# TensorE multiplies constants in more of its gaps: small model, ahead of the scan, first experts

### Which function is being tuned?

```python
x = x + deformable_conv(group_norm(x))          # stage 0: bilinear samples, 9 taps

# stage 1, the small model
y = group_norm(x) * gn_w + gn_b
y = mean over 2x2 pixels                        # 8 x 8 tokens of an image
y, gate = split(w_in @ y)                       # 32 + 32 channels
y = silu(depthwise_3x3(y))
rows, cols = bidir(y along rows), bidir(y along columns)
#   bidir: s = (1 - delta) * s + delta * v, forwards and backwards,
#   delta = sigmoid(wd @ y + bd), v = wv @ y + bv
y = w_out @ (0.5 * (rows + cols) * sigmoid(gate))
x = x + resize_bilinear(y, 16 x 16)

t = tokens(x)
t = t + mamba_forward(ln(t)) + mamba_backward(ln(t)) + ln(t)   # stage 2: 16 states each
t = t + experts_0(ln(t))     # logits, softmax, argmax, one of 8 experts, relu in between
t = t + conformer_block(ln(t))
t = t + experts_1(ln(t))
```

### What was edited?

TensorE's stream gets more constant multiplications: two before and two after the last turn back of stage 0, fifteen behind the statistics of the small model, seven while VectorE scans it, eleven instead of eight ahead of the tokens' first turn, eleven before the spread of the first state and four between its two halves, and fourteen and two ahead of the turns in the first experts. The helper `keep_busy` moves to the head of the stream, the wait for its constants moves ahead of its first use, and a wait for `m_z` goes ahead of the eleven at the scan because they write PD.

```diff
+            def keep_busy(bank, times):
+
+                for _ in range(times):
+                    pe.matmul(bank, cst("ones"), cst("member"), start=True, stop=True)
+
...
+            pe.wait_ge(sem("loaded_low2"), 16)
+            keep_busy(PB[:, 0:512], 2)
             turn_back(PAIRS - 1)
-
+            keep_busy(PB[:, 0:512], 2)
             pe.wait_ge(sem("x1"), PAIRS)
...
             last.then_inc(sem("stat_psum"), 1)
+            keep_busy(PB[:, 0:512], 15)
             pe.wait_ge(sem("l1_w"), 1)
...
+            keep_busy(PA[:, 512:1024], 7)
             pe.wait_ge(sem("sc_state"), 1)
...
-            pe.wait_ge(sem("loaded_low2"), 16)
-            for _ in range(8):
-                pe.matmul(PB[:, 512:1024], cst("ones"), cst("member"), start=True, stop=True)
+            keep_busy(PB[:, 512:1024], 11)
...
+            pe.wait_ge(sem("m_z"), 2)
+            keep_busy(PD[:, 0:512], 11)
             pe.wait_ge(sem("m_bc"), 1)
             pe.wait_ge(sem("m_dt"), 1)
...
                 if first:
+                    keep_busy(PD[:, 0:512], 4)
                     pe.wait_ge(sem("m_bc_first"), 2)
                     pe.wait_ge(sem("m_rest"), 2)
...
                 for h in range(2):
-                    if m == 1:
+                    if m == 0:
+                        keep_busy(PD[:, 0:512], (14, 2)[h])
+                    else:
                         keep_busy(PC[:, 0:512], (14, 10)[h])
                     turn_normed(h, P)
```

More of the change, by code:

```diff
@@ L1597, in turned_out @@
                 pe.wait_ge(sem("turned_out"), turns[0] - later)
-            def keep_busy(bank, times):
-                for _ in range(times):
-                    pe.matmul(bank, cst("ones"), cst("member"), start=True, stop=True)
             def turn_normed(h, cols):
```

### What does the profiler show before the change?

The page is one execution under the profiler, slowest core; times in us unless marked ns, Lnnn a source line. Parts: engine busy times, 40 slices in busy tenths (PEclk is TensorE's granted clock), DMA queues, the critical chain, the costliest instruction groups (busy, mean ns, idle before and its releaser), DMA issues.

```text
span 449.0 us, 5477 instructions
## 1 busy us (share of the span) xinstructions
PE 372.7 (83%) x1877; PEld 198.2 (44%) x1877; DVE 315.4 (70%) x683; ACT 185.4 (41%) x306; POOL 184.2 (41%) x130
## 2 busy tenths in 40 slices
PE   2889994895787767877879999987898798878994
PEld 1468873541232223333355444454565383534441
DVE  3485623569999989899975249867566899476275
ACT  3466444468765557566611001351653403611101
POOL 4575961005899999689853000130553000100000
PEclk9989996697799999999995999998799999979998
DMA  8700000000000000000000000000000000000001
GB/s 335 305 1 1 2 2 1 0 0 0 2 0 0 0 0 0 0 0 1 0 1 0 0 1 1 0 1 0 0 2 1 0 1 1 1 0 1 0 1 23
DMA packets 1464, 7.76 MB, mean 17 GB/s; under 512 B 288, under 2 KB 672, under 8 KB 928
## 3 DMA queue, kind: packets, MB, share of 16 engines
q1 hardware_dynamic: 1440, 7.45, 4.2%
HBM read 7.19 MB, written 0.26 MB: 17 GB/s over the span
## 4 chain that ended last, share of the span: by engine, by line
PE 27%; DVE 22%; ACT 4%; POOL 3%; issue 3%; DVEq 0%; POOLq 0%
PE psum_b L1514 4%; PE psum_a L1653 3%; PE psum_b L1653 3%; DVE ln_stats L873 3%; DVE room L1224 3%; POOL room L341 2%; PE psum_a L1591 2%; DVE ln_aff L1105 2%; DVE ln_mv L876 2%; ACT room L689 2%; DVE ln_mid L1098 2%; PE psum_c L1602 2%; DVE room L1080 2%; PE psum_d L1669 2%; PE psum_c L1669 2%
## 5 line engine op out<-in xcount | busy, mean ns | idle before, releaser
L341 POOL TENSOR_TENSOR room<-room 128x1024 f32<-128x1024 f32 x31 | 72.9, 2357 | 10.8 <-PE psum_b L1514 6.9
L1514 PE MATMUL psum_b<-room,pack_g 128*128 128x512 f32 x120 | 57.0, 599 | 7.3 <-POOL room L341 7.3
L1514 PEld LDWEIGHTS psum_b<-room,pack_g 128*128 128x128 f32 x120 | 22.0, 190 | 29.9 <-issue 18.1
L570 ACT ACTIVATE room<-room,m_a 128x1020 f32<-128x1020 f32 x28 | 31.9, 1139 | 6.5 <-DVE room L982 4.4
L272 POOL TENSOR_TENSOR room<-room 128x768 f32<-128x768 f32 x8 | 21.5, 2712 | 13.9 <-ACT room L458 5.6
L788 DVE TENSOR_TENSOR room<-room 128x1536 f32<-128x1536 f32 x8 | 22.4, 2852 | 3.2 <-PE psum_b L1321 3.2
L1602 PE MATMUL psum_c<-pack_low 128*128 128x512 bf16 x86 | 23.7, 426 | 0.0
L584 ACT ACTIVATE room<-psum_c 128x1024 f32<-128x1024 f32 x18 | 18.4, 1023 | 12.1 <-PE psum_c L1493 10.9
L426 ACT ACTIVATE ln_ve<-ln_mv,pack_gx 128x4 f32<-128x4 f32 x20 | 5.9, 297 | 41.2 <-DVE ln_mv L876 41.2
L413 POOL TENSOR_TENSOR room<-room,c_r 128x1024 f32<-128x1024 f32 x8 | 15.2, 1894 | 18.9 <-DVE c_r L1189 18.9
L578 ACT ACTIVATE room<-psum_c 128x1024 f32<-128x1024 f32 x14 | 14.3, 1024 | 19.6 <-PE psum_c L1487 19.6
(11 more groups left out here) (373 smaller groups left out, 872.7 us busy)
## 6 DMA issues: line engine op xcount, KB each, us to landing
pack_gc<-in_gc SPq DMA_DIRECT2D x1, 1593.0 KB, 13.7
pack_gm<-in_gm SPq DMA_DIRECT2D x1, 1196.0 KB, 10.4
pack_gm<-in_gm SPq DMA_DIRECT2D x1, 1192.0 KB, 16.1
pack_g<-in_g SPq DMA_DIRECT2D x1, 1151.5 KB, 6.4
pack_g<-in_g SPq DMA_DIRECT2D x1, 1012.0 KB, 8.1
pack_gx<-in_gx SPq DMA_DIRECT2D x1, 640.5 KB, 3.5
out<-room SPq DMA_DIRECT2D x2, 128.0 KB, 2.4
pack_low<-in_low SPq DMA_DIRECT2D x1, 224.0 KB, 8.1
```

The source lines that it names most:

```text
L341: pool.tensor_tensor(m_hc[:, k % 2], m_h[:, k % 2], m_cs[k], ALU.mult).then_inc(sem("m_hc"), 1)
L570: act.activation(m_da[:, d, k % 2].rearrange("p (b l) -> p b l", l=HW)[:, :, lo:hi], m_dt[:, d].rearrange("p (b l) -> p b l", l=HW)[:, :, ...
L1514: last = pe.matmul(PB[:, h * 512:(h + 1) * 512], ident, m_hc[:, slot, h * 512:(h + 1) * 512], start=first, stop=last_one, skip_group_check ...
```

### What were the times without the change?

| what | before |
|---|---|
| median of three runs | 449.6 us (446.74 to 454.42) |
| the profiled execution's own time | 450.94 us |
| its span in the trace | 449.0 us |
| mean granted TensorE clock of the span | 0.927 |
| TensorE matmul busy | 372.7 us (83%) |
| VectorE busy | 315.4 us (70%) |
| ScalarE / GpSimd busy | 185.4 / 184.2 us (41%) |
| granted clock, 65 to 70, 70 to 75, 75 to 80, 80 to 85, 85 to 90 us | 0.97, 0.50, 0.50, 0.50, 0.82 |
| granted clock, 100 to 105, 105 to 110, 110 to 115, 115 to 120 us | 1.00, 0.73, 0.50, 0.75 |
| granted clock, 225 to 230, 230 to 235, 235 to 245, 245 to 250 us | 1.00, 0.86, 0.50, 0.78 |
| constant multiplications, 8 from 83.92 us (lower clock most of the time) | 3.31 us |
| two bf16 matmuls of 512 columns in the scan (122.39 to 122.82 us) | 0.43 us apart from the next two |

### Faster or slower?

The kernel now needs 1.4% less time.

The kernel took 442.95 us (median; 441.0 to 445.63) against 451.4 us for the kernel before, measured beside it (446.74 to 454.42): a ratio of 0.9856, 95% interval 0.9814 to 0.9899. Ratios are estimated from the fast runs, so they are not the quotient of the two medians. The profiled execution took 444.6 us, its span is 442.7 us against 449.0, and the mean granted clock rose from 0.927 to 0.974.

What follows compares the result with a forecast made beforehand. It took TensorE's clock as the lever where real matmuls sit on the path: small model 3.1, ahead of the scan perhaps 0.2, first experts 3.5, in all 6.7 of 449.6 us; trimmed a little to 443.2 us, range 438.5 to 448.5.

Steps and rivals of the forecast that it cites:

- The forecast sum of 6.7 us: Whole kernel: the gains expected in the small model, ahead of the scan and in the first experts, 6.7 of 449.6 us.
- The small model's parts, 1.4 + 1.9 - 0.1: Small model: 1.4 us from twenty-four matmuls, about 1.9 from others on that chain, less about 0.1 for two constants.
- the delays named for a bad outcome: If the clock falls anyway: small model held up by 2.8, scan 1.4, first turn 3 us; time about 456 us.
- First experts, 3.5 us: One-hot eviction through first matmul pair: 2.1 us gained; half-speed constants and counts before it some 1.4 us more.
- Small model, 3.1 us: Small model: matmuls at the upper clock gain 3.1 us; fifteen constants, about 3.2 us, fit the 3.67 us gap.
- The 24 matmuls named first: Small model: twenty-four matmuls taking 2.92 us at the lower clock; 1.4 us to be had at the upper.
- the other matmuls: Small model: the remaining matmuls on that chain halve in the same way and give about 1.9 us.
- the danger that the prediction named: The clock falls all the same, constants take twice as long and hold up real work; time about 456 us.
- the four places it named: The 15, 7, 11 and 14 constants, each group taking twice as long if the clock falls all the same.
- The two constants ahead of the last turn back, 0.1 us: Before the last turn back: two added constants cost about 0.1 us.
- Ahead of the scan, nothing or 0.2 us gained: Ahead of the scan: VectorE reaches its first drive without a wait, GpSimd sets the pace behind; nothing, perhaps 0.2 us.

### Why was the prediction right, and which of its steps missed?

The main cause of the gain is TensorE's clock, in the small model and in the first experts, as forecast; with the scan's loss taken off, that is about half of the difference between the traces. In the stage from the scan's end to the second pair of expert matmuls the distance fell from 17.32 to 13.67 us, with the granted clock at 1.00 instead of 0.50. With the constants (the filler multiplications) of the first experts alone the kernel ran like the one before to within 0.01 us up to 231 us, was 3.66 us ahead behind that stage, and took 0.9858 of its time (0.979 to 0.9925). With the constants of the small model alone it took 0.9825 (0.9764 to 0.9887), about 7.9 us less, of which 2.75 us are the small model's own stage in the trace.

- **The time, 443.2 us, and its range, 438.5 to 448.5.** Measured 442.95 us, a ratio of 0.9856; a second measurement of the same kernel gave 441.14 us and 0.9817. The forecast sum of 6.7 us stands beside 6.3 us between the two profiled spans, but it was not made up in the way that was forecast: the stages that the change touches give 3.4 us of the 6.3, and 4.8 of the 8.0 us of the second trace. That the total came out so near is in good part luck. The working was also loose: the small model's parts, 1.4 + 1.9 - 0.1, make 3.2 and not 3.1 us, and the delays named for a bad outcome, 2.8 + 1.4 + 3 on 449.6 us, make 456.8 and not 456.
- **First experts, 3.5 us.** Right for this stage, from the sum behind the scan to the second pair of expert matmuls: 3.65 us. The estimate had been read from the second experts, the same code with its clock up: 2.13 us from the one-hot eviction (the copy of the chosen experts out of PSUM) to the first expert matmul and 0.86 us for the first pair. Both distances came out to the hundredth. It is not what these constants give every time: with the small model's part in place and theirs left out, the clock came back early by itself in the trace, and they were worth 1.6 us there. Even that was gone by the second experts: from the same sum to their one-hot eviction that trace took 172.3 us, and the second trace of the whole change, whose clock fell again in the attention, 172.9.
- **Small model, 3.1 us.** The mechanism was right, the size too large: it is 2.7 us in the four traces (one of them with four constants instead of eleven ahead of the tokens' first turn) in which the clock held to that turn. The 24 matmuls named first gave 1.3 us of the 1.4 expected, so the other matmuls gave about 1.4 of 1.9. (The 24 matmuls of 1.53 us that served as a measure are those of stage 0's sampled convolution, not of the offset convolution.) In the fifth trace, the first of the whole change, the stage gained only 0.5 us. There the clock fell at 78 us and the eleven constants took 0.43 us each and held up the turn, the transposition of the normalised tiles: VectorE waited 1.89 us for it. That is the danger that the prediction named, constants at the lower clock that hold up real work, in one of the four places it named.
- **The two constants ahead of the last turn back, 0.1 us.** Nothing: from the eviction of the convolution to the residual sum it is 0.72 us before and 0.71 us after.
- **Ahead of the scan, nothing or 0.2 us gained.** This step failed. VectorE's chain to its first drive, the product that feeds the scan, is untouched, as forecast (22.69 us from the eviction of the tokens' first turn to the drive in both). But the prediction left out what comes behind it: the constants put the clock's fall off, from 107 to 112 us, onto the skip product (the scan's direct path) and the first gathers (TensorE's sums of the weighted states). The skip product took 2.75 us instead of 1.88, and GpSimd, which sets the pace (busy 4.92 us in each 5 us from 115 to 130 us before), waited 0.89 us for the gather. In the five traces of kernels with the scan's constants the scan is 0.2, 0.8, 1.2, 1.4 and 1.6 us longer than the 120.60 us of before; in the two without them it is unchanged (120.58 and 120.62). With the scan's constants alone the time was 0.9997 (0.9951 to 1.0043), so a loss of this size is shown in the traces and not in the time.
- **What the sum left out.** The touched stages make up 3.4 us of the 6.3 between the profiled spans. 1.87 us lie ahead of 64 us, before the first added instruction: the granted clock of the kernel before was 0.66 from 25 to 30 us, 1.00 in the kernel after, and its offset convolution had taken 6.22 us, 5.18 after. This part is luck as far as the traces show: with four constants instead of eleven ahead of the tokens' first turn the instructions up to there are the same as in the whole change, and that trace reached the end of stage 0 at 67.12 us, against 63.85 and 63.48 us in the two traces of the whole change and 65.72 before. About 1 us more lies in the conformer block and the second experts, which the change does not touch. Whether the stretches behind the change are better on average is not settled: the kernel before has spans from 444.8 to 452.3 us by itself, yet with the small model's constants alone all six executions (440.8 to 445.9 us) were faster than all seventeen of the kernel before beside them (448.4 to 455.0), and the medians lie 7.9 us apart, where that stage gave 2.75. Why the rest of the kernel gained with them stays open.

The Trainium skill (TensorE: Matmul & The Clock Gate, Part 1: The HAM clock gate) says that the number of slow matmuls at the start of one and the same kernel varies between runs. The traces show the like in the middle of this kernel: the eleven constants took 2.55 us in one trace of the whole change and 4.7 us in the other, with the same instructions throughout.

The same page of the Trainium skill says (HAM oscillation — how this bites in real kernels) that idle gaps of the engine send it back to the lower clock in the middle of a kernel. One trace agrees: with four constants instead of eleven ahead of the tokens' first turn, TensorE idled 1.40 us there, and the eight matmuls of the convolution behind it took 6.67 us, 3.67 us with eleven. The first trace of the whole change does not: there the clock fell at 78 us with no gap longer than 0.38 us in the 5 us before.

### What carries over to other kernels?

Read what a clock gap is worth from the same code elsewhere in the trace with its clock up, stage by stage, and only where TensorE is on the chain. Size the filler to the gap and look behind it: where the engine idles, a filler that is too short lets the clock fall on the work that follows (3.0 us here), one that runs at the lower clock takes twice its time (and cost 1.6 us here), and one in a place where TensorE has slack can shift the fall to where it has none (up to 1.6 us here). Follow a gain to the end of the kernel too: the 1.6 us that the first experts' constants gave beside the small model's were lost again in the attention. Since the clock falls elsewhere from one execution to the next, judge by several traces and by timed rounds, not by the difference of two traces: about half of that difference lay outside the stages that were changed.

### What did the runs show of the hardware that had not been expected?

The clock fell at 78 us in the kernel after although TensorE had no idle stretch longer than 0.38 us between 73 and 78 us; behind the last constant, at 74.7 us, the matmuls there are small (sixteen with weights of 128 x 32, eight of 32 x 64). In another trace of the same instructions it did not fall.

The same 48 matmuls of the offset convolution near the start take different times while the granted clock reads 1.00 in both traces from 5 to 15 us. Timelines of TensorE, the kernel before and then the second trace of the whole change:

```profile
9.44 6.22 PE L1286 MATMUL psum_b<-room,pack_g 128*32 128x256 f32 x48 [2.23 <-ACT room L446]
```

```profile
9.59 4.71 PE L1291 MATMUL psum_b<-room,pack_g 128*32 128x256 f32 x48 [2.23 <-ACT room L446]
```

The granted clock of the first microseconds is thus not to be trusted by itself: the durations differ by 1.5 us where it shows no difference.
